# The gate scores of fourteen tiles moved beside the last attention's output; the threshold search in twelve rounds of six thresholds; row numbers made by TensorE

### Which function is being tuned?

```python
x = x + _L1_xattn_ref(_layernorm(x), ctx, ctx, mask, ...)      # per batch, 16 heads
x = x + _L1_ffn_ref(_layernorm(x), Wg, W1, W2, W3)

def _L1_ffn_ref(x, Wg, W1, W2, W3):
    scores = (x_flat @ Wg.T).T                                 # 8 experts x 2048 tokens
    top_vals, token_idx = jax.lax.top_k(scores, 256)
    token_w = jax.nn.softmax(top_vals, axis=-1)
    xg = x_flat[token_idx]
    h = jax.nn.silu(einsum('eic,ehc->eih', xg, W1)) * einsum('eic,ehc->eih', xg, W3)
    y = einsum('eih,ech->eic', h, W2) * token_w[..., None]
    return zeros_like(x_flat).at[token_idx.reshape(-1)].add(y.reshape(-1, c))
```

### Which lines change?

The gate's transposes of tiles 0 to 13 and the copies behind them get steps in the pipeline (262 to 269), the gate matmuls of these tiles follow the last step, and the last batch's two tiles come after them. The constants on GpSimd move from step 206 to 246 and grow: per threshold and stride, two to three single-column memsets. The search works on an ordered integer key, upper 16 bits and then the rest, in six rounds to each half with strides of 7**5 down to 1; a round tries six thresholds, four counted by VectorE and two by ScalarE as sums of signs. The turning of the expert weights and the reduction of the maxima are put between the rounds. The one-hot codes are written as 32 comparisons of one value each in bfloat16, the row-number matmuls become 16 of 128x128 by 256 columns, and the row numbers are spread over the partitions by a mask, two matmuls, a mask and a sum in place of two DMAs.

```diff
-    constants=-20, constants_moe=206, moe_load=216,
+    constants=-20, constants_moe=246, moe_load=216,
+    gate_turn0=262, gate_turn1=263, gate_turn2=267, gate_turn3=268,
+    gate_copy0=263, gate_copy1=264, gate_copy2=268, gate_copy3=269,
...
+        GATE = ((range(0, 4), score_ps[0]), (range(4, 8), score_ps[1]), (range(8, 12), st_ps[0]),
+                (range(12, 14), st_ps[1]), (range(14, 16), score_ps[0]))
...
+        STRIDES = [7 ** i for i in range(5, -1, -1)]
+        SIGNS = (1.0, 1.0, 1.0, 1.0, -1.0, -1.0)
+        NTRY, NVEC = len(SIGNS), 4
+        NSTEP = 2 * len(STRIDES)
...
-            sp.wait_ge(idrows_ready, 1)
-            sp.dma_start(idscr.rearrange("e (h l) -> h e l", l=16), idrows[:, :, :]).then_inc(ids_stored, 16)
-            sp.wait_ge(ids_stored, 16)
-            sp.dma_start(ids[:, :].rearrange("p (e i) -> p e i", i=2), idscr.rearrange("e (p i) -> p e i", i=2)
-                         ).then_inc(ids_ready, 16)
...
                 pool.iota(tokp[:, :], pattern=[[0, 2]], base=0, channel_multiplier=1,
                           allow_small_or_imprecise_dtypes=True)
...
+                step_(pool.iota(tilen[:, :].rearrange("p (c e) -> p c e", e=E), pattern=[[1, NT], [0, E]], base=0,
+                                channel_multiplier=0, allow_small_or_imprecise_dtypes=True))
+                pool.tensor_copy(tileb[:, :], tilen[:, :])
+                step_(pool.memset(spread[:, :, :], 1.0))
+                v_ = spread[:, :, :].rearrange("p u (g l) -> p u g l", l=16)
+                step_(pool.affine_select(out=v_, in_=v_, compare_op=ALU.is_ge, fill=0.0, base=0,
+                                         pattern=[[-64, 2], [-8, 8], [0, 16]], channel_multiplier=1))
+                step_(pool.affine_select(out=v_, in_=v_, compare_op=ALU.is_ge, fill=0.0, base=7,
+                                         pattern=[[64, 2], [8, 8], [0, 16]], channel_multiplier=-1))
+                for j, sign_ in enumerate(SIGNS):
+                    pool.memset(room[:, j:j + 1], CAP - 0.5 if sign_ > 0 else 2 * CAP - B * S - 1.0)
+                    pool.memset(signed[:, j:j + 1], sign_)
+                    for i, d in enumerate(STRIDES):
+                        off = (j + 1) * d if sign_ > 0 else 0.5 - (j + 1) * d
+                        pool.memset(offset[:, i, j:j + 1], off)
+                        pool.memset(stride[:, i, j:j + 1], sign_ * d)
+                        if i == 0:
+                            pool.memset(first[:, j:j + 1], off - sign_ * 2.0 ** 15)
...
+            tt(place[:, 1, 0:TP, :], hot_low[:, 0:TP, :], tileb[:, :].unsqueeze(1).to_broadcast([P, TP, P]),
+               ALU.mult).then_inc(hot_tiles, 1)
             pool.wait_ge(rows_out, 32)
-            pool.wait_ge(ids_ready, 16)
+            pool.wait_ge(ids_ready, 1)
...
+            def gate_copy(j):
+                act.wait_ge(zT6_psum, j + 1)
+                tiles, ps = GATE[j]
+                copy(zT6[:, tiles.start:tiles.stop, :], ps[:, 0:P * len(tiles)]).then_inc(zT6_ready, 1)
...
+            gate_copy(4)
+            for n in range(NSTEP):
+                key, k = (upper, whole)[n // len(STRIDES)], n % len(STRIDES)
+                f = tried if k > 0 else (first, offset[:, 0, :])[n // len(STRIDES)]
+                act.wait_ge(try_ready, n + 1)
+                with nc.allow_low_precision(reason="a sum of 128 signs is a whole number of at most 8 bits"):
+                    for j in range(NVEC, NTRY):
+                        ins = act.activation(scandj[j - NVEC], key, ACT.Sign, bias=f[:, j:j + 1],
+                                             accum_out=cntb[:, j:j + 1])
+                ins.then_inc(sign_ready, 1)
+                act.wait_ge(moe_turned, n + 1)
+                copy(turn_moe[n][1], turn_bank(n)[:, :].rearrange("p (k n) -> p k n", n=P)).then_inc(moe_wT, 1)
             act.wait_ge(nm_ready, 1)
             act.activation(ex[:, :], sc[:, :], ACT.Exp, bias=g[:, 2:3]).then_inc(gate_exp, 1)
-            for i in range(len(turn_moe)):
-                act.wait_ge(moe_turned, i + 1)
-                copy(turn_moe[i][1], turn_bank(i)[:, :].rearrange("p (k n) -> p k n", n=P)).then_inc(moe_wT, 1)
...
+            def gate_turn(j):
+                tiles, ps = GATE[j]
+                pe.wait_ge(z_ready[NMOE], tiles.stop // 2)
+                if j == 0:
+                    pe.wait_ge(s_maxed, NTILE)
+                if j == 2:
+                    pe.wait_ge(exp_done, NTILE)
+                if j == 4:
+                    pe.wait_ge(zT6_ready, 1)
+                for k, c in enumerate(tiles):
+                    ins = tr(ps[:, P * k:P * k + P], z6[:, c, :], ident[:, :])
+                ins.then_inc(zT6_psum, 1)
+            def gate_scores(j):
+                pe.wait_ge(zT6_ready, j + 1)
+                for c in GATE[j][0]:
+                    ins = mm(o_ps[:, 0:P], wg_pad[:, 120 - E * c:248 - E * c], zT6[:, c, :], start=(c == 0),
+                             stop=(c == NT - 1))
+                return ins
...
+                for j in range(4):
+                    if step == AT[f"gate_turn{j}"]:
+                        gate_turn(j)
+            for j in range(4):
+                gate_scores(j)
+            gate_turn(4)
+            gate_scores(4).then_inc(pick_psum, 1)
+            pe.wait_ge(ld_moe, 48)
             pe.wait_ge(pool_late, 2)
...
-                    ins = tr(banks[j][:, P * k:P * k + P], z6[:, 4 * j + k, :], ident[:, :])
...
-            for c in range(NT):
...
+            for n in range(NSTEP):
+                if n >= 4:
+                    pe.wait_ge(moe_wT, n - 3)
+                for k, src in enumerate(turn_moe[n][0]):
+                    ins = tr(turn_bank(n)[:, P * k:P * k + P], src, ident[:, :])
+                ins.then_inc(moe_turned, 1)
+                pe.wait_ge(cnt_ready, n + 1)
+                pe.wait_ge(sign_ready, n + 1)
+                mm(o_ps[:, 256:256 + NTRY], blockb[:, :], cntb[:, :], start=True, stop=True).then_inc(tot_psum, 1)
+                if n == 0:
+                    pe.wait_ge(pick_ready, 1)
+                    tr(t_ps[0:1, 0:P], g[:, 0:1], ident[:, :]).then_inc(pick_psum, 1)
+                if n == 2:
+                    pe.wait_ge(pick_ready, 2)
+                    mm(t_ps[:, 128:129], m8[0:1, P:2 * P], ones[0:1, 0:1], start=True, stop=True)
+                    mm(t_ps[:, 136:136 + E], ones[0:1, :], m8[0:1, P:P + E], start=True, stop=True).then_inc(pick_psum, 1)
...
-            for e in range(E):
-                for c in range(NT):
-                    n = E * c + e
-                    ins = mm(st_ps[0][0:16, 32 * e:32 * e + 32].rearrange("p (v k) -> p v k", v=2), hot_high[:, n, :],
-                             place[:, :, n, :], start=(c == 0), stop=(c == NT - 1))
+            for c in range(NT):
+                ins = mm(st_ps[0][:, 0:S].rearrange("p (v k e) -> p v k e", v=2, e=E), hot_high[:, c, :, :].rearrange("p k e -> p (k e)"),
+                         place[:, :, :, E * c:E * c + E], start=(c == 0), stop=(c == NT - 1))
             ins.then_inc(id_psum, 1)
+            pe.wait_ge(idpair_ready, 1)
+            for u in range(2):
+                ins = mm(st_ps[1][:, S * u:S * u + S], spread[:, u, :], idpair[:, :, :, :], start=True, stop=True)
+            ins.then_inc(idspread_psum, 1)
...
+            dve.tensor_reduce(lowmask[:, :], ident[:, :].rearrange("p (j l) -> p l j", l=16), AX.X, ALU.max)
             dve.wait_ge(pick_psum, 1)
             link(dve.tensor_copy(sc[:, :], o_ps[:, 0:P]))
...
-            ts(eq[:, :], sc[:, :], 0.0, None, ALU.is_ge, ALU.add, accum_out=cntb[:, 0:1]).then_inc(cnt_ready, 1)
...
-            link(tt(F[:, 0:width], shifted[:, 0, 0:width], V.to_broadcast([P, width]), ALU.bitwise_xor))
-            for k, (b, bits) in enumerate(DIGITS):
-                width = 2 ** bits - 1
-                for j in range(width):
-                    ins = ts(cand[j], sc[:, :], F[:, j:j + 1].bitcast(F32), None, ALU.is_ge, ALU.add,
-                             accum_out=cntb[:, j:j + 1])
+            dve.memset(found[:, :], -2.0 ** 15)
+            link(ts(key_i, sc[:, :].bitcast(I32), 31, 1, ALU.arith_shift_right, ALU.logical_shift_right))
+            link(tt(key_i, key_i, sc[:, :].bitcast(I32), ALU.bitwise_xor))
+            link(ts(parts_i, key_i, 16, None, ALU.arith_shift_right))
+            dve.tensor_copy(upper, parts_i).then_inc(try_ready, 1)
+            def meanwhile(m):
+                if m == 0:
+                    dve.tensor_reduce(g[:, 0:1], sc[:, :], AX.X, ALU.max).then_inc(pick_ready, 1)
+                if m == 1:
+                    dve.wait_ge(pick_psum, 2)
+                    link(dve.tensor_reduce(m8[0:1, 0:E], t_ps[0:1, 0:P].rearrange("p (c e) -> p e c", e=E), AX.X, ALU.max))
+                if m == 2:
+                    ts(m8[0:1, P:2 * P].rearrange("p (c e) -> p c e", e=E),
```

(185 more changed lines are left out.)

### What does the profiler show before the change?

How to read it: one execution, slowest core, us unless ns; L and a number is a source line. 1 busy time by engine, 2 the same in 40 slices (tenths; PEclk the granted TensorE clock), 3 DMA queues, 4 the chain that set the end, 5 groups by cost and what they waited for, 6 DMA issues and landing times.

```text
span 573.9 us, 11107 instructions
## 1 busy us (share of the span) xinstructions
PE 436.2 (76%) x3686; PEld 267.3 (47%) x3686; DVE 372.6 (65%) x1448; ACT 276.2 (48%) x673; POOL 280.1 (49%) x546
## 2 busy tenths in 40 slices
PE   2465888887888988989898999889896663138770
PEld 1242444443564655646464655444343541138760
DVE  6932766799869787797869676577712288704441
ACT  2212126767738576675757465676664231102220
POOL 8154633655546767466565666555201000225874
PEclk9999999999989999999999999999998755567886
DMA  7013441343441313324141321328100400012332
GB/s 182 16 28 93 112 122 37 93 122 86 105 120 31 121 59 93 107 74 121 31 120 48 104 58 57 86 72 231 60 3 2 146 2 0 0 16 37 38 38 22
DMA packets 50792, 41.49 MB, mean 72 GB/s; under 512 B 5976, under 2 KB 45360, under 8 KB 50736
## 3 DMA queue, kind: packets, MB, share of 16 engines
q1 hardware_dynamic: 46742, 38.41, 24.4%
q0 software_dynamic: 2816, 2.10, 2.8%
q10 hardware_dynamic: 1178, 0.27, 0.2%
HBM read 24.60 MB, written 15.77 MB: 70 GB/s over the span
## 4 chain that ended last, share of the span: by engine, by line
PE 42%; DVE 28%; POOL 9%; ACT 9%; issue 7%; DMA 4%; POOLq 0%; SPq 0%; ACTq 0%; DVEq 0%
PE pv_ps L1086 7%; DVE mx L1455 5%; PE st_ps L1071 5%; PE work_ps L1151 5%; ACT probs_all L799 4%; PE st_ps L1058 4%; DVE junk L1459 3%; POOL out L697 3%; PE score_ps L1045 3%; PE work_ps L998 2%; DMA out<-zT_all,ids 2%; DVE ei L1590 2%; PE work_ps L1025 2%; PE work_ps L1013 1%; PE work_ps L983 1%
## 5 line engine op out<-in xcount | busy, mean ns | idle before, releaser
L799 ACT ACTIVATE probs_all<-st_ps 128x512 f32<-128x512 f32 x256 | 143.1, 594 | 47.0 <-PE st_ps L1071 46.1
L1459 DVE CUSTOM_DVE_ANT_0 junk<-score_ps,mask 128x256 bf16<-128x256 f32 x256 | 94.4, 418 | 42.0 <-PE score_ps L1045 41.5
L1045 PE MATMUL score_ps<-stk_all 48*128 48x256 bf16 x512 | 93.1, 290 | 12.3 <-DVE mx L1455 10.1
L1455 DVE TENSOR_REDUCE mx<-score_ps 128x2 f32<-128x512 f32 x128 | 83.6, 679 | 27.3 <-PE score_ps L1045 26.2
L1071 PE MATMUL st_ps<-stk_all 51*128 51x256 bf16 x512 | 83.0, 277 | 8.3 <-ACT probs_all L799 7.2
L1086 PE MATMUL pv_ps<-probs_all,vx 128*18 128x256 f32 x1024 | 68.6, 386 | 0.0
L1071 PEld LDWEIGHTS st_ps<-stk_all 51*128 51x128 bf16 x512 | 37.1, 95 | 50.2 <-issue 26.8
L1045 PEld LDWEIGHTS score_ps<-stk_all 48*128 48x128 bf16 x512 | 35.2, 97 | 31.3 <-DVE mx L1455 23.0
L1058 PE MATMUL st_ps<-mbias,identb 128*128 128x512 bf16 x128 | 43.0, 384 | 8.4 <-ACT probs_all L799 6.2
L589 POOL TENSOR_SCALAR shift<-mv_all 128x2 f32<-128x2 f32 x40 | 9.5, 237 | 67.6 <-DVE mv_all L1334 67.1
L753 ACT ACTIVATE z_all<-x_all,shift,inv_root 128x128 f32<-128x128 f32 x64 | 27.8, 490 | 17.2 <-POOL shift L592 17.1
(11 more groups left out here) (327 smaller groups left out, 995.8 us busy)
## 6 DMA issues: line engine op xcount, KB each, us to landing
stk_all<-kscr SPq DMA_DIRECT2D x32, 192.0 KB
stk_all<-qscr SPq DMA_DIRECT2D x32, 192.0 KB
hotw<-hotscr SPq DMA_DIRECT2D x8, 512.0 KB, 4.5
kscr<-kparts SPq DMA_DIRECT2D x16, 192.0 KB, 2.1
qscr<-qparts SPq DMA_DIRECT2D x16, 192.0 KB, 2.1
kscr<-kparts SPq DMA_DIRECT2D x16, 128.0 KB, 2.1
qscr<-qparts SPq DMA_DIRECT2D x16, 128.0 KB, 2.1
ctx_in<-in_ctx SPq DMA_DIRECT2D x8, 128.0 KB, 3.5
```

Of the source, the lines that this page charges most:

```text
L799: act.activation(probs[n % 12][:, :, :], st_ps[n % 2][:, :], ACT.Exp, scale=SCALE).then_inc(exp_done, 1)
L1045: ins = mm(score_ps[n % 2][:, S * i:S * i + S], qst[k % 3][r0:r0 + MROW, t, P * qt:P * qt + P], kst[k % 3][r0:r0 + MROW, t, :], start=True ...
L1455: dve.tensor_reduce(mx[k % 2][:, qt, 2 * pair:2 * pair + 2], s2, AX.X, ALU.max).then_inc(s_maxed, 1)
L1459: ins = dve.tensor_tensor_reduce(junk[m % 2][:, i, :], s2[:, i, :], mask[:, qt, :], 1.0, -3.0e38, ALU.mult, ALU.max, mx[k % 2][:, qt, h:h ...
```

### How fast was the old version?

| what | before |
| --- | --- |
| time, median of 3 (lowest to highest) | 575.35 us (573.02 to 576.4) |
| the profiled execution, its own time | 575.62 us |
| its span | 573.9 us |
| busy share of the span: PE, PEld, DVE, ACT, POOL | 76%, 47%, 65%, 48%, 49% |
| chain that ended last, by engine | PE 42%, DVE 28%, POOL 9%, ACT 9%, issue 7%, DMA 4% |

### Faster or slower?

The kernel now needs 2.6% less time.

| what | before | after |
| --- | --- | --- |
| time, median of 4 (lowest to highest) | 575.25 us (573.02 to 576.4) | 559.35 us (557.56 to 561.93) |
| ratio after to before, 95% interval | | 0.9736 (0.9692 to 0.978) |
| the profiled execution, its own time; span | 575.62 us; 573.9 us | 557.79 us; 556.0 us |
| busy share: PE, PEld, DVE, ACT, POOL | 76%, 47%, 65%, 48%, 49% | 78%, 47%, 66%, 51%, 51% |

What follows compares the result with a forecast made beforehand. From 447.03 us the kernel was taken as one serial chain without slack until the first gather. Gate, search, and codes with matmuls and row numbers gave 575.4 - 3.5 - 5.3 - 4.3 = 562.3 us, range 558 to 568 us for 8 times in 10.

Steps and rivals of the forecast that it cites:

- Gate, 7.6 us now: Gate scores after the last normalisation: 7.6 us, about 1.7 us staying; net saving 3.5 us after the charged delay.
- I charge 2.4 us of delay: End of the attention: GpSimd's added constants hold up ScalarE, which also gets four gate copies; cost 2.4 us.
- 18 us of work in 14.5 us of idle time: GpSimd before batch six's normalisation: some 90 memsets at about 0.1 us each beside other constants, against its idle time.
- twelve rounds of about 2.0 us ... 26.8: Search: 32.1 us falls to 26.8, with 1.3 for the key, 0.6 between halves, 0.9 for slipped work; saving 5.3 us.
- The 0.9 us charged for work slipped between rounds: Search: allowance of 0.9 us, within the 26.8 us, for other work put between rounds.
- ScalarE's two signs: Search round: two signs on ScalarE take 0.41 us each, just hidden behind VectorE's four counts.
- Codes, matmuls, row numbers, "12.0": Stages before the first gather: 16.3 us falls to 12.0 (codes 5.1, matmuls 3.5, the rest 3.4); saving 4.3 us.
- the 13.1 us forecast: Whole saving forecast: gate 3.5 us net, search 5.3 us, codes, matmuls and row numbers 4.3 us.
- The strongest rival: Search: ScalarE's signs and weight copies do not fit, 3 us a round, 39 us; slower by over 0.5% had chance 0.03.
- about 578 us: Whole kernel's time if search takes 39 us, narrow codes gain nothing and constants hold the attention back by 6 us.

### Why was the prediction right, and where some of its steps missed?

The forecast was 562.3 us (558 to 568), and 559.35 us was measured. Its reason held: from the last normalisation on, the kernel is one serial chain, so whatever a stage loses in length counts in full. The main cause of the measured 15.9 us is that three of these stages became shorter. The gate fell from 7.68 to 1.70 us, the search with the slots behind it from 40.03 to 34.03, and the codes and row numbers from 16.29 to 12.92. Undone one at a time on the chip, the gate's move gave back 6.7 us, the search 6.75 us and the codes with the row numbers 2.3 us. By the lengths between the attention's last copy and the first gather, the three undone parts come to 7.2, 6.2 and 3.4 us. The 2.3 us is within the scatter of four timings and rests on the lengths. That the three times add up to 15.7 of the 15.9 us is closer than timings with 2 to 6 us between lowest and highest can promise.

Point by point:

- **Gate, 7.6 us now, of which two transposes, a copy and two matmuls, "about 1.7 us", stay.** Measured 7.68 and 1.70. Right.
- **"I charge 2.4 us of delay" for some 90 new one-column constants on GpSimd and four gate copies on ScalarE.** This step failed: the end of the attention was not longer but 0.59 us shorter (8.65 to 8.06 us). ScalarE's last copy for the attention started at 439.03 us, 0.04 us behind TensorE's transposes as in the kernel before, with the gate copies around it. GpSimd's constants were taken for 18 us of work in 14.5 us of idle time. They took 12.2 us, as the order of time on GpSimd shows in the kernel after:

```profile
421.85 0.10 POOL L595 MEMSET room<- 128x1 f32 x1
421.88 0.10 POOL L596 MEMSET signed<- 128x1 f32 x1
...
424.81 0.10 POOL L603 MEMSET emask<- 128x8 f32 x1
...
431.31 0.41 POOL L611 TENSOR_SCALAR_AFFINE_SELECT below<-below 128x128 f32<-128x128 f32 x1
...
434.10 0.23 POOL L618 TENSOR_SCALAR shift<-mv_all 128x2 f32<-128x2 f32 x1 [2.38 <-DVE mv_all L1398]
```

A memset lasts 0.10 us, but the next one starts 0.03 us after its start: 90 of them fill the 3.0 us from 421.85 to 424.81, not 9. GpSimd is done at 431.31 + 0.41 = 431.72 and waits 2.38 us more for VectorE's statistics. The sum took the duration of one for the pace of many.

- **What the forecast did not see is TensorE's clock.** In the kernel before, TensorE had gaps in its work from 438 us on and the granted clock fell to 0.50 (1.2 GHz) at about 441 us, ahead of the last projection; the gate work started at that speed. Busy time by stretch, kernel before:

```profile
438.00:441.00 3.00, 1.10 (x14) 0.59 (x6) 1.23 (x3) 1.15 (x3) 0.00 (x0) 1.00 0.00 0
441.00:450.00 9.00, 4.52 (x21) 3.97 (x21) 2.35 (x21) 2.57 (x6) 1.37 (x4) 0.50 0.20 65
```

and the kernel after, in which gate transposes and then gate matmuls fill these gaps:

```profile
440.00:444.00 4.00, 3.62 (x33) 3.42 (x31) 1.41 (x6) 1.21 (x4) 1.35 (x4) 1.00 0.00 0
```

  The projection's four passes take 0.46 us in place of 0.87, the turning of the attention 0.44 in place of 0.51. The Trainium skill's page "TensorE: Matmul & The Clock Gate", section "What's actually happening", says that the default state is throttled and that activity releases it; the rows agree, full speed with the work in the gaps and half without. For the end of the attention the transposes alone are enough: with the fourteen tiles' matmuls held back behind the last normalisation it still took 8.06 us, at a granted clock of 1.00 from 442 to 444 us. The gate itself is another matter. With those matmuls held back, TensorE was idle for 3.7 us ahead of them, the clock fell to 0.50 in this pause, and the 28 passes of these matmuls took 6.07 us on the chain of waits. In the kernel after the same passes take 3.29 us and are done before the last batch is normalised:

```profile
440.33 3.29 PE L1213 MATMUL pv_ps<-oT_all,wg_pad 128*128 128x128 f32 x28
```

  With them held back the kernel took 565.49 us, 6.1 more. So of the gate's 6.7 us (7.2 by the stages) turning and copying tiles early brings only 0.5 us (1.45 by the stages); the rest comes with the early matmuls: about half of it is that their passes left the chain, the other half that they no longer run at half speed (3.29 against 6.07 us).

- **Search, "twelve rounds of about 2.0 us ... 26.8".** The search of before had a round for the sign, fifteen of three thresholds and one for the last bit, 32.06 us with the maxima; the new one measured 26.06 us (445.82 to 471.88), of it 1.44 for the key and 24.62 for twelve rounds and the step between the halves. The round is right at 1.99 us. The 0.9 us charged for work slipped between rounds was too much: two rounds show it, 0.35 us in all. One is 2.08 us (449.25 to 451.33), the other 2.25 (451.33 to 455.57 are two rounds, of 1.99 and 2.25). In the longer one VectorE waited 0.26 us for TensorE, which had matmuls of the maxima (1.02 us) and four weight transposes (1.04 us) ahead of the counts' matmul; the rest of the slipped work fits into VectorE's wait for that matmul. ScalarE's two signs are 0.4 us each, are read at 450.04 in a round whose last count on VectorE ends at 450.41, and the chain of waits never goes through them. The saving was 6.0, not 5.3 us.
- **Codes, matmuls, row numbers, "12.0".** Measured 12.92 us: codes 5.27 (5.1 forecast), matmuls 3.63 (3.5), row numbers 4.02 (3.4). Row numbers are spread over the partitions by masks, two matmuls and a sum; the sum over the masked pieces alone takes 1.08 us, and GpSimd starts the first gather 0.84 us of issue time behind its ids, as it did before. That is 0.9 us too little in the sum.

Together: 2.4 us of delay that did not come, 0.6 us of faster attention end and 0.7 us more from the search, less 0.9 us on the row numbers, are the 2.8 us by which the saving was above the 13.1 us forecast. The strongest rival, rounds of 3 us because ScalarE's signs and weight copies do not fit, had no part: ScalarE waited for the next thresholds in nine rounds, 5.6 us in all. The time given for that rival, about 578 us, does not follow from its own terms: 6 us of delay, a search of 39 us and codes that stay at 7.5 us in place of 5.1 come to about 580 us.

### What carries over to other kernels?

Where a pipeline ends in a serial chain, the work of all but the last item belongs into the pipeline's last gaps, and all of it: early transposes kept TensorE at full speed for the end of the attention, but only with the matmuls early too were no half-speed passes left in the gate, and just two tiles behind the last batch. In a search whose round is a fixed hop over engines, more thresholds a round are cheap as long as a second engine counts beside the first: six for 1.99 us against three for 1.83. For short independent instructions, take the price from start to start in the trace, not from the duration of one.

### What did the runs show of the hardware?

VectorE and GpSimd took turns, not shares, while the codes were written. In the kernel after, GpSimd's multiply of 512 elements ran first and VectorE's sixteen comparisons, which began at nearly the same moment, took 1 us longer:

```profile
481.49 2.70 DVE L1710 TENSOR_SCALAR probs_all<-t 128x128 bf16<-128x128 bf16 x16
...
481.65 1.17 POOL L732 TENSOR_TENSOR probs_all<-probs_all,tileb 128x512 bf16<-128x512 bf16 x1 [38.45 <-DVE probs_all L1707]
```

By instruction (ns min/median/max), one of the sixteen took as long as GpSimd's multiply, the others 0.18 us:

```profile
L1710 DVE TENSOR_SCALAR probs_all<-t x16: 179/181/1174, 481.5 to 484.0; 128x128 bf16<-128x128 bf16 x16
```

With the gate put back it ran the other way round, VectorE undisturbed and GpSimd's multiply stretched over it:

```profile
489.77 1.73 DVE L1708 TENSOR_SCALAR probs_all<-t 128x128 bf16<-128x128 bf16 x16
...
489.94 3.43 POOL L732 TENSOR_TENSOR probs_all<-probs_all,tileb 128x512 bf16<-128x512 bf16 x1 [45.13 <-DVE probs_all L1705]
491.40 0.96 DVE L1710 TENSOR_TENSOR probs_all<-probs_all,tileb 128x1536 bf16<-128x1536 bf16 x1
```

The stage is as long either way, 5.27 and 5.29 us. The Trainium skill's page "SBUF — State Buffer", section "Who interferes with whom", describes a port pair that GpSimd and VectorE in its 2-port modes share, held by one for a whole instruction while the other fully blocks. The first order agrees with it. In the second GpSimd was held up over many of VectorE's instructions and ended 1.0 us behind the last of them (493.37 against 492.36); which of them held it the rows do not show, and no run here took GpSimd's share away.

Slower stretches of TensorE inside the pipeline move its end from one execution to the next: the six profiles reach the last attention copy between 435.88 and 438.94 us. Two of the shifts were traced. In the kernel whose gate matmuls were held back the granted clock averaged 0.63 from 124 to 128 us, where the kernel after had 1.00, and it was 1.5 us behind at 141 us; at 142 us the clock fell again, sixteen attention matmuls took 1.83 us instead of 0.99, and from then on it was 3.1 us behind. The other is at 88 us, where sixteen attention matmuls took 1.84 us in two of the six profiles and 0.99 us in the other four. There the granted clock does not tell the speed: in the kernel before a bf16 matmul of 256 columns took twice as long at 86 us as at 100 us, and the granted clock reads 1.00 at both.

```profile
85.90 0.21 PE st_ps L1071
...
99.77 0.10 PE st_ps L1071
...
84.00:88.00 4.00, 4.00 (x24) 2.44 (x22) 3.11 (x11) 1.86 (x5) 1.66 (x6) 1.00 0.67 131
```
